# One Trainium2 core, a graph-attention block and an attention block with experts: earlier third weight load, narrow denominators, three job and three score banks

### What does this kernel compute?

```python
def _gat_layer(x, src, dst, W, a_src, a_dst, bias, concat):      # layer 1: 4 heads of 512
    h = (x @ W).reshape(N, H, C)
    e = leaky_relu(al_s[src] + al_d[dst], 0.2)
    ex = exp(e - segment_max(e, dst)[dst])
    denom = segment_sum(ex, dst)
    alpha = ex / (denom[dst] + 1e-16)
    out = segment_sum(h[src] * alpha[:, :, None], dst)
...
def _attention(x, Wqkv, Wproj):                                   # T = 1250, H = 12, HD = 64
    q, k, v = split(x @ Wqkv)
    attn = softmax(einsum('bqhd,bkhd->bhqk', q, k) * HD ** -0.5)
    return einsum('bhqk,bkhd->bqhd', attn, v).reshape(B, T, D) @ Wproj
```

### What was edited?

First, the third piece's load is issued on SyncE once the first piece has been split, ahead of the zeros, and ScalarE loads its exponential table after the first two splits. Second, the denominators of a unit are no longer 20 matmuls 128 columns wide beside the first chunk, but 20 matmuls 32 columns wide in four quarters of the array behind that chunk; VectorE copies the four partial sums, scaled by 1/32, and one float32 matmul with ones sums and spreads them during the second chunk. Third, the scores take three banks (one per head and slot, in turn) and the jobs of later pairs three.

```diff
@@ aggregate_heads, VectorE
+            def copy_sums(u):
+                w = units[u][1][1]
+                dve.wait_ge(den_summed, u + 1)
+                dve.tensor_scalar(parts[:, 0:w], DEN[:, 0:w], 1 / QUARTER, None, ALU.mult).then_inc(den_copied, 1)
             def invert(u):
                 w = units[u][1][1]
-                dve.wait_ge(den_summed, u + 1)
+                dve.wait_ge(den_spread, u + 1)
...
+                if n + 2 in slot_after and slot_after[n + 2] % HCC == 0:
+                    copy_sums(slot_after[n + 2] // HCC)
                 if n + 1 in slot_after and slot_after[n + 1] % HCC == 0:
                     invert(slot_after[n + 1] // HCC)
@@ aggregate_heads, TensorE
+            def sum_weights(u):
...
+                if u >= 1:
+                    pe.wait_ge(inverse_ready, u)
+                for r in range(KP):
+                    for q, (p, k) in enumerate(((p_hi, 2 * r), (p_hi, 2 * r + 1), (p_lo, 2 * r), (p_lo, 2 * r + 1))):
+                        ins = pe.matmul(DEN[q * QUARTER:(q + 1) * QUARTER, 0:w], s.ones16[:, 0:QUARTER], p[:, k, :],
+                                        start=(r == 0), stop=(r == KP - 1))
+                ins.then_inc(den_summed, 1)
+            def spread_sums(u):
+                w = units[u][1][1]
+                pe.wait_ge(den_copied, u + 1)
+                pe.matmul(DEN[:, 0:w], s.ones[:, :], parts[:, 0:w], start=True, stop=True).then_inc(den_spread, 1)
...
-                        if c == 0:
-                            pe.matmul(DEN[:, 0:w], s.ones16[:, :], p_hi[:, k, :], start=(k == 0), stop=False)
-                            ins = pe.matmul(DEN[:, 0:w], s.ones16[:, :], p_lo[:, k, :], start=False, stop=(k == NT - 1))
-                            if k == NT - 1:
-                                ins.then_inc(den_summed, 1)
                         ins = pair_product(pe, AGG[n % 3][:, 0:w], h_hi[:, k, cols], h_lo[:, k, cols],
                                            p_hi[:, k, :], p_lo[:, k, :], k == 0, k == NT - 1)
...
+                        if c == 1 and k == SPREAD_AT:
+                            spread_sums(u)
                     ins.then_inc(summed, 1)
+                    if c == 0:
+                        sum_weights(u)
@@ attend
-        ACC, DEN = s.ps[4], s.ps[5]
+        ACC, DEN = s.ps[3], s.ps[4]
+        JOB_BANKS, SCORE_BANKS = 3, 3
...
-            return s.ps[n % LEAD_BANKS] if i == 0 else s.ps[6 + (i * JOBS + n) % 2]
+            return s.ps[n % LEAD_BANKS] if i == 0 else s.ps[5 + (i * JOBS + n) % JOB_BANKS]
@@ attend, SyncE
+            sp.wait_ge(w_lo_ready, 1)
+            load_qkv(sp, w32, w_qkv, 0, 2, w_loaded[0])
             sp.wait_ge(zeroed, 2)
...
-            for n in range(3 * PAIRS):
+            for n in range(3, 3 * PAIRS):
@@ attend, ScalarE
+            for m in range(2):
+                split(0, m)
             act.activation(warm[:, :], s.ones[:, 0:1], ACT.Exp)
-            for m in range(3):
-                split(0, m)
+            split(0, 2)
...
                 for hd in range(2):
-                    ins = act.activation(work[0:r, n % RING, hd, 0:w], s.ps[2 * (n % 2) + hd][0:r, 0:w], ACT.Exp,
-                                         scale=scale)
-                ins.then_inc(exp_ready, 1)
+                    act.activation(work[0:r, n % RING, hd, 0:w], s.ps[(2 * n + hd) % SCORE_BANKS][0:r, 0:w], ACT.Exp,
+                                   scale=scale).then_inc(exp_ready, 1)
@@ attend, TensorE
-                    pe.wait_ge(job_dve, i * JOBS + n - 1)
+                    pe.wait_ge(job_dve, i * JOBS + n - JOB_BANKS + 1)
...
-                if n >= 2:
-                    pe.wait_ge(exp_ready, n - 1)
                 for hd in range(2):
-                    out = s.ps[2 * (n % 2) + hd][0:r, 0:w]
+                    m = 2 * n + hd
+                    if m >= SCORE_BANKS:
+                        pe.wait_ge(exp_ready, m - SCORE_BANKS + 1)
+                    out = s.ps[m % SCORE_BANKS][0:r, 0:w]
```

More of the change, by code:

```diff
@@ L1238, in aggregate_heads @@
     VALUES, EXPS, OUTS = 4, 2, 3
+    QUARTER, SPREAD_AT = P // 4, 5
     with ExitStack() as scope:
@@ L1251, in aggregate_heads @@
         inverse = sb("inverse", [P, 2, WIDE], F32)
+        parts = sb("parts", [P, WIDE], F32)
         value = sb("value", [P, VALUES, WIDE], F32)
@@ L1260, in aggregate_heads @@
         den_summed = sem("den_summed")
+        den_copied = sem("den_copied")
+        den_spread = sem("den_spread")
         inverse_ready = sem("inverse_ready")
@@ L1381, in _ @@
                 if slot < chunks and slot % HCC == 0 and slot // HCC >= inverted:
+                    copy_sums(slot // HCC)
                     invert(slot // HCC)
@@ L1391, in _ @@
         def _(pe):
+            def sum_weights(u):
+                w = units[u][1][1]
+                p_hi, p_lo = weights.hi[:, u % 2, :, 0:w], weights.lo[:, u % 2, :, 0:w]
+                if u >= 1:
[6 more added lines that the diff above has]
+            def spread_sums(u):
+                w = units[u][1][1]
+                pe.wait_ge(den_copied, u + 1)
+                pe.matmul(DEN[:, 0:w], s.ones[:, :], parts[:, 0:w], start=True, stop=True).then_inc(den_spread, 1)
             weights.spread(pe, 0)
@@ L1401, in _ @@
                             pe.wait_ge(weights.lo_ready, KP * u + k // 2 + 1)
[L1402 to L1407, removed]
+                        if c == 0 and k == 0 and u + 2 < len(units):
+                            weights.spread(pe, u + 2)
                         if k == 0 and n >= 3:
                             pe.wait_ge(scaled, n - 2)
-                        if c == 0:
-                            pe.matmul(DEN[:, 0:w], s.ones16[:, :], p_hi[:, k, :], start=(k == 0), stop=False)
-                            ins = pe.matmul(DEN[:, 0:w], s.ones16[:, :], p_lo[:, k, :], start=False, stop=(k == NT - 1))
-                            if k == NT - 1:
-                                ins.then_inc(den_summed, 1)
                         ins = pair_product(pe, AGG[n % 3][:, 0:w], h_hi[:, k, cols], h_lo[:, k, cols],
@@ L1994, in _ @@
                              .bitcast(F32).unsqueeze(1).to_broadcast([P, idle, DHALF])).then_inc(slots_zeroed, 16)
-            for n in range(3 * PAIRS):
+            for n in range(3, 3 * PAIRS):
                 i, m = divmod(n, 3)
-                if n < 2:
-                    continue
                 sp.wait_ge(w_lo_ready, n - 1)
@@ L2077, in _ @@
                 for hd in range(2):
-                    ins = act.activation(work[0:r, n % RING, hd, 0:w], s.ps[2 * (n % 2) + hd][0:r, 0:w], ACT.Exp,
-                                         scale=scale)
-                ins.then_inc(exp_ready, 1)
+                    act.activation(work[0:r, n % RING, hd, 0:w], s.ps[(2 * n + hd) % SCORE_BANKS][0:r, 0:w], ACT.Exp,
+                                   scale=scale).then_inc(exp_ready, 1)
                 if k == 2 and n > NT:
                     copy_den(act, n // NT - 1)
-                act.wait_ge(exp_ready, n + 1)
+                act.wait_ge(exp_ready, 2 * n + 2)
                 if n >= RING:
```

### What did one profiled run look like?

How to read it: one execution, slowest core, us unless ns; L and a number is a source line. 1 busy time by engine, 2 the same in 40 slices (tenths; PEclk the granted TensorE clock), 3 DMA queues, 4 the chain that set the end, 5 groups by cost and what they waited for, 6 DMA issues and landing times. The chain is left out here.

```text
span 2050.2 us, 32020 instructions
## 1 busy us (share of the span) xinstructions
PE 1720.0 (84%) x11666; PEld 966.2 (47%) x11667; DVE 1317.2 (64%) x2430; ACT 1080.7 (53%) x1887; POOL 656.9 (32%) x744
## 2 busy tenths in 40 slices
PE   4889795999997899688638999999999979439995
PEld 2444343555554466455315545454545435325663
DVE  8778778777774321596347667777776757636424
ACT  4775436877773200364313666666675873236431
POOL 7887103533341000051200433333333441330004
PEclk9999996999999899899879999999999999769998
DMA  4011100011112611031250000000000002488537
GB/s 163 1 42 42 26 14 24 18 34 35 34 34 67 216 47 37 19 103 39 106 192 16 24 9 17 9 17 9 9 1 1 1 26 77 161 300 309 192 117 272
DMA packets 88538, 146.66 MB, mean 72 GB/s; under 512 B 14866, under 2 KB 57106, under 8 KB 88384
## 3 DMA queue, kind: packets, MB, share of 16 engines
q1 hardware_dynamic: 82400, 118.21, 17.2%
q0 software_dynamic: 5984, 26.39, 3.8%
HBM read 91.13 MB, written 53.44 MB: 71 GB/s over the span
## 5 line engine op out<-in xcount | busy, mean ns | idle before, releaser
L2021 POOL TENSOR_TENSOR a_p_lo<-a_work,a_p_hi 128x416 f16<-128x416 f32 (+3 forms) x220 | 217.8, 1015 | 432.3 <-ACT a_p_hi L2087 432.3
L2133 DVE TENSOR_REDUCE a_maxima<-bank 128x1 f32<-128x418 f32 (+3 forms) x360 | 194.3, 580 | 15.4 <-PE bank L2226 10.5
L2078 ACT ACTIVATE a_work<-bank 128x416 f32<-128x416 f32 (+2 forms) x360 | 165.8, 513 | 40.0 <-PE bank L2248 39.0
L1203 POOL TENSOR_TENSOR x<-g_work,g_p_hi 128x416 f16<-128x416 f32 (+1 forms) x120 | 122.3, 1041 | 166.5 <-ACT g_p_hi L1197 165.7
L2087 ACT ACTIVATE a_p_hi<-a_work 128x832 f16<-128x832 f32 (+2 forms) x180 | 161.6, 898 | 5.2
L75 PE MATMUL bank<-g_p_hi,h_hi 128*128 128x416 f16 (+1 forms) x480 | 163.4, 340 | 0.0
L77 PE MATMUL bank<-g_p_hi,h_lo 128*128 128x416 f16 (+1 forms) x480 | 162.9, 339 | 0.0
L76 PE MATMUL bank<-x,h_hi 128*128 128x416 f16 (+1 forms) x480 | 162.8, 339 | 0.0
L258 POOL TENSOR_SCALAR h_hi<-e_iota,e_table 125x128 f16<-125x128 f16 x240 | 154.6, 666 | 12.9 <-PE bank L468 12.9
L2226 PE MATMUL bank<-a_k,a_q 128*128 128x418 f16 (+3 forms) x360 | 110.4, 351 | 54.8 <-DVE a_k L2121 33.8
L2247 PE MATMUL bank<-a_q,a_k 128*128 128x416 f16 (+2 forms) x360 | 123.9, 344 | 7.7 <-DVE a_q L2137 7.7
(11 more groups left out here) (375 smaller groups left out, 4760.8 us busy)
## 6 DMA issues: line engine op xcount, KB each, us to landing
x_w<-in_L_ffn_W SPq DMA_DIRECT2D x48, 384.0 KB, 5.3
slot_rows<-a_stack SPq DMA_DIRECT2D x2, 5184.0 KB, 22.8
x_row<-slot_rows SPq DMA_DIRECT2D x27, 384.0 KB, 3.8
slot_out<-x_y SPq DMA_DIRECT2D x27, 384.0 KB, 4.7
qkv_w<-in_L_ffn_Wqkv SPq DMA_DIRECT2D x18, 384.0 KB, 3.5
p_w<-in_L_gnn_W SPq DMA_DIRECT2D x4, 1536.0 KB, 6.8
w<-in_L_gnn_W SPq DMA_DIRECT2D x16, 384.0 KB, 5.7
p_x_hi<-hidden_hi POOLq DMA_DIRECT2D x4, 1024.0 KB, 8.4
```

What stands on the lines that cost most here:

```text
L1203: ins = pool.tensor_tensor(self.lo[:, u % 2, k + i, 0:w], work[:, i, :], self.hi[:, u % 2, k + i, 0:w], ALU.subtract)
L2021: ins = pool.tensor_tensor(p_lo[0:r, n % RING, hd, 0:w], work[0:r, n % RING, hd, 0:w], p_hi[0:r, n % RING, hd, 0:w], ALU.subtract)
L2078: ins = act.activation(work[0:r, n % RING, hd, 0:w], s.ps[2 * (n % 2) + hd][0:r, 0:w], ACT.Exp, scale=scale)
L2133: ins = dve.tensor_reduce(maxima[0:rows(t), hd * NT + t, g:g + 1], bank[0:rows(t), 0:w], AX.X, ALU.max)
```

### How long did it take before?

| what | value |
|---|---|
| time, median of 3 runs | 2050.55 us (2047.8 to 2053.05) |
| profiled execution: its own time / span | 2051.94 us / 2050.2 us |
| busy share PE / DVE / ACT / POOL | 84% / 64% / 53% / 32% |
| first layer's aggregation, matmuls | about 349 to 640 us |
| attention's lead | about 1010 to 1105 us |
| attention's slots | about 1105 to 1665 us |
| window 1005 to 1060 us: PE busy, granted clock | 17.55 us, 0.62 |
| a load of one piece of W_qkv, 384 KB: median from issue to landing | 3.5 us |
| drain of one q or k job (512 columns) on ScalarE, of one head | 0.59 us, two per job |
| mean of one exponential on ScalarE | 513 ns |
| table load for the exponential at the start of the lead | 1.28 us |

### What was predicted before the run?

The prediction took TensorE, or a wait of TensorE, to set the end of each of three stages. Lead -30 us, aggregation -17 us and slots net 0 gave 2003 us, range 1986 to 2024.

### What happened to the run time?

The kernel now needs 2.6% less time.

The changed kernel takes 1998.35 us (median of 4 runs, 1997.06 to 2000.18) against 2051.49 us before (median of 4 runs, three of them those of the table above): a ratio of 0.9744, 95% interval 0.9730 to 0.9757. It is faster by 53.1 us; the profiled spans differ by 51.8 us, from 2050.2 to 1998.4 us.

The account below looks back on a forecast made before the run.

Parts of the forecast that it names:

- The lead: Attention's lead: loading the third piece ahead of the zeros takes off 29 us, the moved table load 1 us; sum -30 us.
- VectorE's reductions pace the rest: Lead, after the removed wait: VectorE's reductions pace what follows, so the regained clock adds little.
- the zeros would land in time for the lead's last maximum: Lead: zeros, now behind the load, should land well before the last maximum asks for them; no size given.
- The aggregation: Denominators in four quarters save 1.5 us for each of 12 units, 18 us; with part taken back, -17 us.
- Four 32-column matmuls: Aggregation: if four go in one step of 0.17 us, 20 denominator matmuls become five steps, 0.9 us instead of 3.5.
- the bound of 0.87: Aggregation: the float32 spread takes at most 0.87 us, by the float32 row of 512 columns in 1.06 us.
- The part given back: Aggregation: VectorE and ScalarE, busy for 39 of 50 us, may take back part of 18 us, leaving -17.
- The slots: Attention slots: job-bank gain against scores waiting for an exponential of the slot before; net 0, within 10 us.
- the third job bank: Slots: a third bank may win half of the 17.8 us that TensorE waits for job banks.
- the score bank taken away: Slots: second head's scores wait for the previous slot's exponential, behind a 1.2 us drain in q and k slots; net 0.
- The way to end slower: Quarters run one after the other and scores wait on ScalarE in every slot, 0.3 us or more in 180: 2060 us.

### Why was the prediction right?

The forecast was 2003 us, within 1986 to 2024; measured were 1998.35 us.

The main cause: in the attention's lead, the load of the third piece of weights stood in the queue behind the zeros. ScalarE, which works in order, waited 38.2 us for it before it drained the q and k products that lay finished in PSUM, VectorE waited 38.0 us behind ScalarE, and TensorE stood still for 29.8 us. Ahead of the zeros the piece was split 3.8 us after its issue, and the lead went from 98.6 to 70.1 us, 28.5 of the 53.1 us won. With only the load put back behind the zeros the kernel took 0.9901 of the time before instead of 0.9744, the lead was 99.8 us, and the waits of ScalarE and TensorE were there again. The second cause is the denominators in four quarters (16.3 us), the third the banks (some 5 to 7 us).

Point by point:

- The lead was forecast at -30 us, 29 for the wait and 1 for the table load, and gave -28.5. The step held. TensorE's wait ahead of the first maxima fell from 29.8 to 2.4 us, its wait ahead of the first product from 7.7 to 6.3 us. That VectorE's reductions pace the rest, so that nothing more comes of it, fits: from the first maxima to the first score it took 46.5 us before and 47.8 after, with VectorE busy for 41.3 and 42.6 us of it; the granted clock there was 0.87 and 0.90. What the forecast did not take apart is why the late piece hurt so much. With the load late, but its split moved behind the q and k jobs on ScalarE and VectorE, the first maxima waited 2.0 us instead of 31.8 (with the split in its old place), TensorE lost 10.4 us at the first v product, and the lead was 9.1 us longer than after the change. Two thirds of the loss were thus the order of the work on these two engines, one third the load itself.
- That the zeros would land in time for the lead's last maximum held: VectorE went from the last maxima, begun at 1052.04 us, to the step behind its wait for the zeros at 1053.42 us without a pause.
- The aggregation was forecast at -17 us and gave -16.3. Four 32-column matmuls did go in one step. The gross was larger than said: 1.79 us a unit instead of 3.54, 21 us for 12 units against the 18 forecast, mostly since the float32 spread took 0.70 us, below the bound of 0.87. With wide denominators in the new place the stage took 306.5 us, 19 to 21 us more than with quarters. Four other traces with the same quarters have 285.8 to 285.9 us, so that the gain is nearer to 18 us; the trace of the changed kernel lies 1.5 us above them, and in it alone the granted clock was 0.91 between 360 and 370 us, where these four have 1.00.
- The part given back was put down to VectorE and ScalarE, and that step named the wrong engine. The stage with wide denominators took some 2.8 us longer in the new place than in the old, and the wait that grew there, from 0.7 to 3.1 us, was TensorE's for the weights of the first unit, which GpSimd makes and the denominators had covered. With the quarters it is 3.5 us. VectorE and ScalarE ended none of TensorE's waits in this stage, though VectorE is now busy for 91.5 of 100 us instead of 77.9 (400 to 500 us).
- The slots were forecast at 0, within 10 us, and gave -5.2. Both mechanisms were there, and both terms were set too small: the third job bank was to win half of the 17.8 us that TensorE waited for job banks, some 9 us, and won 19.2 us, so all of them; the score bank taken away was to cost as much as that (net 0) and cost 12.6 us, with single waits of up to 1.48 us. The two errors, 10.3 and 3.7 us, stand against each other in the sum, so that the net missed by only 5 to 7 us. That this step stayed within its 10 us is in part luck.
- The way to end slower, four quarters one after the other and score waits in every slot, was put at 2060 us, which is not the sum of its own terms. Score waits of 0.3 us in 180 slots are 54 us, and quarters one after the other some 13 us (the spread and two changes of shape in 12 units); with the lead's 30 us and 9 us for the job bank taken off, that gives about 2078 us from 2050.55. It did not come: four quarters went in one step, and only 20 scores waited on ScalarE, 10.5 us in all.

### What carries over to other kernels?

A small load that the next work needs belongs ahead of large stores in the same queue (28.5 us here); and where it may come late, the instruction that waits for it belongs behind the work that does not need it, on every engine that works in order (20 of 30 us here). Sums by a matrix of ones need only one quarter of TensorE's columns: four such products at once and one spread cost half of the wide form here, even with two changes of shape. When banks are moved from one use to another, measure the price of the one less and the gain of the one more separately, as the two can be two and three times their difference, as here.

### What did the runs show of the hardware?

The issue of a large store held SyncE's queue for long. The timeline of SyncE in the kernel before:

```profile
1011.31 9.24 SPq L1987 DMA_DIRECT2D slot_rows<-a_stack  x2
1020.59 17.98 SPq L1992 DMA_DIRECT2D slot_out<-a_stack  x2
1038.62 14.84 SPq L1811 DMA_DIRECT2D qkv_w<-in_L_ffn_Wqkv  x3
```

The four stores of zeros (twice 5,184 KB and twice 1,344 KB) kept the queue for 27 us of issue alone, the two small ones for longer (17.98 us) than the two large ones (9.24); why is not shown. So the load behind them was issued only 27.3 us after the first store, and ScalarE could split the piece only at 1051.23, 12.6 us after that; ahead of the stores the whole way took 3.8 us. In the changed kernel two loads of the same size for the next pair now stand behind the zeros and took 12.2 us to land. The Trainium skill, page "DMA: Bandwidth & Descriptors", section "Queues, rings and completion order", says that on each DMA engine the descriptors of one ring are consumed in order. The 12.6 us against 3.8 agree with that, but do not show it: the DMA engines were also busy with the bytes of the stores.

The change from full-width to narrow matmuls and back was cheap: 0.27 us instead of 0.177 between two starts, some 0.1 us each way.
